# A gated convolution mixer and a ternary feed-forward block on eight cores: all mixers ahead of all feed-forward parts, with turned rows in two buffers

### What is the reference?

```python
def reference(x, W_in, conv_w, conv_b, W_out, w_gate, w_up, w_down):   # x (8, 4096, 1024)
    # mixer
    a, g = split(layernorm(x) @ W_in, 2)               # W_in (1024, 4096)
    y = silu(causal_depthwise_conv4(a * sigmoid(g), conv_w) + conv_b)
    x = x + y @ W_out                                  # W_out (2048, 1024)
    # feed-forward, int8 activations (per token), ternary weights (per tensor)
    h = layernorm(x)
    p = silu(bitlinear(h, w_gate)) * bitlinear(h, w_up)   # w_gate, w_up (4096, 1024)
    return x + bitlinear(p, w_down)                    # w_down (1024, 4096)

def bitlinear(x, w):
    s = 127 / max|x| per row;   xq = clip(round(x * s), -128, 127) / s
    k = 1 / mean|w|;            wq = clip(round(w * k), -1, 1) / k
    return xq @ wq.T
```

### Which lines change?

The order of the stages becomes IN, OUT for all 8 tiles and then G, D for all 8 tiles. The turned rows of LayerNorm 1 get two buffers (tiles by turns); the one that is free in the feed-forward half holds the turned quantised rows. LayerNorm 2 of the tile before and LayerNorm 1 of the tile to come are cut into steps of one block that stand beside the groups of IN; only the normalising of two blocks and the adding of the rows are left in OUT. The sums over the feed-forward weights and their quantising are spread one piece per group over IN 1 to 3 and IN 4 to 6. The first LayerNorm goes block by block, with one fewer input block and two staged weight pieces ahead of it in the queues instead of eight. In G the last two slabs go token block by token block, so that the scale of a block's products is known while other blocks are still computed; ScalarE then scales the products and VectorE only clips them, and D takes its units in the order in which they are ready.

```diff
-LEAD = 4
-NSTG = 8
+NSTG = 6
+G_UNITS = [(j, b) for j in range(6) for b in range(4)] + [(j, b) for b in range(4) for j in (6, 7)]
+D_UNITS = [(s, b) for b in range(4) for s in (0, 1)] + [(s, b) for s in (2, 3) for b in range(4)]
 def schedule(nt):
-    lead = min(LEAD, nt)
-    order = []
-    for t in range(lead):
-        order += [("IN", t), ("OUT", t)]
-    rest = [(k, t) for t in range(lead, nt) for k in ("IN", "OUT")]
-    for f in range(nt):
-        order.append(("G", f))
-        if rest:
-            order.append(rest.pop(0))
-            if rest and f == nt - 2:
-                order.append(rest.pop(0))
-        order.append(("D", f))
-    return order
+    return [(k, t) for t in range(nt) for k in ("IN", "OUT")] + [(k, t) for t in range(nt) for k in ("G", "D")]
...
+    n = (nt - 2) // 2
     plan = {}
-    for units, kind in ((one, "sum"), (two, "val")):
-        n = len(units)
-        for i, (st, t, u) in enumerate(units):
-            key = (st, t, u if st == "IN" else 0)
-            take = [(kind, k) for k in range(i * 48 // n, (i + 1) * 48 // n)]
-            plan.setdefault(key, []).extend(take)
+    for kind, tiles in (("sum", range(1, 1 + n)), ("val", range(1 + n, nt - 1))):
+        units = [(t, g) for t in tiles for g in range(16)]
+        for i, unit in enumerate(units):
+            m = len(units)
+            plan[unit] = [(kind, k) for k in range(i * 48 // m, (i + 1) * 48 // m)]
...
+LN2_IN = {0: (("S", 0), ("S", 1)), 1: (("S", 2), ("S", 3), ("V", 0)), 2: (("M", 0),), 3: (("M", 1),),
+          4: (("M", 2),), 5: (("M", 3), ("R", 0)), 6: (("Q", 0),), 7: (("Q", 1),), 8: (("Q", 2),),
+          9: (("Q", 3),)}
+LN2_G = {1: (("S", 0),), 3: (("S", 1),), 5: (("S", 2),), 7: (("S", 3), ("V", 0)), 10: (("M", 0),),
+         12: (("M", 1),), 14: (("M", 2),), 16: (("M", 3), ("R", 0)), 18: (("Q", 0),), 20: (("Q", 1),),
+         22: (("Q", 2),), 24: (("Q", 3),)}
+LN1_IN = {10: (("S", 0),), 11: (("S", 1),), 12: (("S", 2),), 13: (("S", 3), ("V", 0)), 14: (("N", 0),),
+          15: (("N", 1),)}
+SQRT2_IN, SQRT2_G, SQRT1_IN = 2, 9, 14
...
-    SW_AFTER = ("IN", 2) if lead >= 3 else (("IN", 1) if nt > 1 else ("IN", 0))
+    SW_AFTER = ("IN", (nt - 2) // 2)
...
-    yh = A("yh", [128, 16 * T], BF16)
-    yl = A("yl", [128, 16 * T], BF16)
-    xth = A("xth", [128, 8 * T], BF16)
-    xtl = A("xtl", [128, 8 * T], BF16)
-    qt = A("qt", [128, 8 * T], BF16)
+    E = A("E", [128, 2 * 2048], F32)
+    EI = E.bitcast(I32)
+    lnb = A("lnb", [128, 1024], F32)
+    lnI = lnb.bitcast(I32)
+    X = A("X", [128, 32 * T], BF16)
...
+    for t in range(nt):
+        if t + 1 < nt:
+            for b in range(4):
+                w_add("LN1", t + 1, b)
         for b in range(4):
-            w_add("LN1", t, b)
+            w_add("OUT", t, b)
+        for g in range(16):
+            if t:
+                for step, b in LN2_IN.get(g, ()):
+                    if step == "Q":
+                        plan_q(t - 1, b)
+            if t + 1 < nt:
+                for step, b in LN1_IN.get(g, ()):
+                    if step == "N":
+                        plan_n(t + 1, b)
+            for kind, k in plan.get((t, g), ()):
+                if kind == "val":
+                    h_add("val", k)
+                    jobs.append(("VAL", k))
+        if t + 1 < nt:
+            plan_n(t + 1, 2)
+            plan_n(t + 1, 3)
+        else:
+            jobs.append(("QT", 0))
         for b in range(4):
...
+        for i, (s, b) in enumerate(D_UNITS):
+            h_add("pq", f, s, b)
+            jobs.append(("PQ", f, s, b))
+            if i == 9 and f + 1 < nt:
+                jobs.append(("QT", f + 1))
+        for b in range(4):
+            jobs.append(("D", f, b))
...
+    def xt(t, part, c):
+        o = (t % 2) * 16 * T + part * 8 * T + c * T
+        return X[:, o:o + T]
+    def xt_turned(t, part, b):
+        return bass.AP(X, (t % 2) * 16 * T + part * 8 * T + b * 128, [[32 * T, 128], [T, 8], [1, 128]])
+    QT0 = (nt % 2) * 16 * T
...
+                for u, (j, b) in enumerate(G_UNITS):
+                    pr = u % 4
+                    if b == 0:
+                        slab_wait(n0 + j)
+                    e.wait_ge(v_pair[pr], base[st][pr] + u // 4)
+                    for c in range(8):
...
+                for s, b in D_UNITS:
+                    if b == 0:
+                        slab_wait(n0 + s)
+                    e.wait_ge(*h_val("pq", t, s, b))
+                    if s == 0:
+                        e.wait_ge(v_pair[b], base[st][b])
...
+        def normalise(t, b):
+            n = w_use[("LN1", t, b)]
+            v.sync()
+            v(e.tensor_scalar(w_ap(n), w_ap(n), mv1[:, 2 * b:2 * b + 1], rr1[:, b:b + 1],
+                              Alu.subtract, Alu.mult))
+            h_free("xh", t, b)
+            v.sync()
+            v(e.tensor_copy(h_ap("xh", t, b), w_ap(n)))
+            h_free("xl", t, b)
+            v.sync()
+            v(e.tensor_tensor(h_ap("xl", t, b), w_ap(n), h_ap("xh", t, b), Alu.subtract), v_xl)
+        def ln1(t, slot):
+            for step, b in LN1_IN.get(slot, ()):
                 n = w_use[("LN1", t, b)]
-                w_wait(n)
-                stats(n, b, st1, mv1)
-            variance(mv1, va1, v_var1)
-            e.wait_ge(a_rt1, t + 1)
-            v(e.reciprocal(rr1[:], rt1[:]))
-            v.sync()
-            for b in range(4):
-                n = w_use[("LN1", t, b)]
-                v(e.tensor_scalar(w_ap(n), w_ap(n), mv1[:, 2 * b:2 * b + 1], rr1[:, b:b + 1],
-                                  Alu.subtract, Alu.mult))
-                h_free("xh", t, b)
-                v.sync()
-                v(e.tensor_copy(h_ap("xh", t, b), w_ap(n)))
-                h_free("xl", t, b)
-                v.sync()
-                v(e.tensor_tensor(h_ap("xl", t, b), w_ap(n), h_ap("xh", t, b), Alu.subtract), v_xl)
-            v.sync()
+                if step == "S":
+                    w_wait(n)
+                    stats(n, b, st1, mv1)
+                elif step == "V":
+                    v.sync()
+                    v(e.tensor_scalar(va1[:], bass.AP(mv1, 1, [[8, 128], [2, 4]]), EPS, None, Alu.add), v_var1)
+                else:
+                    if b == 0:
+                        e.wait_ge(a_rt1, 4 + t)
+                        v(e.reciprocal(rr1[:], rt1[:]))
+                    normalise(t, b)
+        def ln1_first():
+            for b in range(5):
+                if b < 4:
+                    w_wait(w_use[("LN1", 0, b)])
+                    stats(w_use[("LN1", 0, b)], b, st1, mv1)
+                    v.sync()
+                    v(e.tensor_scalar(va1[:, b:b + 1], mv1[:, 2 * b + 1:2 * b + 2], EPS, None, Alu.add), v_var1)
+                if b:
+                    e.wait_ge(a_rt1, b)
+                    v(e.reciprocal(rr1[:, b - 1:b], rt1[:, b - 1:b]))
+                    normalise(0, b - 1)
...
+        def pq(f, s, b):
+            e.wait_ge(a_pq, 16 * f + D_UNITS.index((s, b)) + 1)
+            h_free("pq", f, s, b)
+            v(e.tensor_scalar(h_ap("pq", f, s, b), PI[:, b * 4096 + s * 1024:b * 4096 + (s + 1) * 1024],
+                              -128.0, 127.0, Alu.max, Alu.min), v_pq)
+        def product_rows(f, b):
+            c = slice(4 * f + b, 4 * f + b + 1)
+            m, q = amp[:, b:b + 1], kq[:, b:b + 1]
+            v.sync()
+            v(e.tensor_reduce(m, mxp[:, 8 * b:8 * b + 8], axis=AX, op=Alu.max))
...
+        def gate_unit(t, st, u):
+            j, b = G_UNITS[u]
+            pr = u % 4
+            s_ = (sg, sy)[u % 2]
+            e.wait_ge(p_pair[pr], base[st][pr] + u // 4 + 1)
...
-        ln1(0)
+        ln1_first()
...
+                    if t:
+                        ln2(t - 1, LN2_IN.get(g, ()))
+                    if t + 1 < nt:
+                        ln1(t + 1, g)
+                    vals((t, g))
...
-                if f is not None:
-                    pq_rows(f)
                 if t + 1 < nt:
-                    ln1(t + 1)
-                if f is not None:
-                    for m in range(16):
-                        pq(f, m)
-                vals(("OUT", t, 0))
-                ln2(t, st)
+                    normalise(t + 1, 2)
+                    normalise(t + 1, 3)
+                add_rows(t, st)
...
+                for u in range(32):
+                    gate_unit(t, st, u)
+                    if t == 0:
+                        ln2(nt - 1, LN2_G.get(u, ()))
+                    if u >= 26:
+                        pq(t, *D_UNITS[u - 26])
+                    if G_UNITS[u][0] == 7:
+                        product_rows(t, G_UNITS[u][1])
+                for s, b in D_UNITS[6:]:
+                    pq(t, s, b)
...
+        def pq(f, i):
+            s, b = D_UNITS[i]
+            src = slice(b * 4096 + s * 1024, b * 4096 + (s + 1) * 1024)
+            e.wait_ge(v_rows, 4 * f + b + 1)
```

(215 more changed lines are left out.)

131 lines of the change are left out of this document (24 added, 107 removed).

### What does the profiler show before the change?

The page is one execution under the profiler, slowest core; times in us unless marked ns, Lnnn a source line. Parts: engine busy times, 40 slices in busy tenths (PEclk is TensorE's granted clock), DMA queues, the critical chain, the costliest instruction groups (busy, mean ns, idle before and its releaser), DMA issues.

```text
span 3644.6 us, 41521 instructions; the slowest of 8 cores (3546.8 to 3644.6 us)
## 1 busy us (share of the span) xinstructions
PE 3323.0 (91%) x15174; PEld 1505.4 (41%) x15362; DVE 1739.6 (48%) x2814; ACT 592.7 (16%) x721; POOL 162.0 (4%) x294
## 2 busy tenths in 40 slices
PE   2999996985799299999899999969999999999998
PEld 0444442442344144444344444424444444444443
DVE  2775643550674446524434733343562453473334
ACT  0231340320343111111011102001110101110020
POOL 0000000000000000000000000000000000000000
PEclk9999998997899699999999999989999999999999
DMA  6678689669999725434942632883353295262533
GB/s 191 202 231 274 241 293 175 237 188 142 283 292 262 194 71 139 125 117 96 202 152 90 154 105 103 121 191 116 113 142 127 81 208 173 82 150 103 166 107 81
DMA packets 330346, 594.18 MB, mean 163 GB/s; under 512 B 247200, under 2 KB 247200, under 8 KB 277920
## 3 DMA queue, kind: packets, MB, share of 16 engines
q0 software_dynamic: 41472, 302.01, 25.7%
q1 hardware_dynamic: 271392, 163.66, 23.5%
q10 hardware_dynamic: 17280, 125.84, 11.0%
HBM read 453.03 MB, written 79.69 MB: 146 GB/s over the span
## 4 chain that ended last, share of the span: by engine, by line
PE 80%; SPq 10%; DMA 5%; DVE 3%; issue 1%; ACT 0%; DVEq 0%; ACTq 0%
PE pb L400 12%; PE pb L354 12%; PE pb L385 12%; PE pb L387 12%; PE pb L355 12%; PE pb L353 12%; SPq L848 9%; PE pb L369 7%; DMA P<-H 1%; DMA convb_s<-convb 1%; DMA xth<-H 1%; DMA xtl<-H 1%; SPq L866 1%; DMA wf<-H 1%; SPq L823 1%
## 5 line engine op out<-in xcount | busy, mean ns | idle before, releaser
L353 PE MATMUL pb<-xth,R 128*128 128x512 bf16 x2004 | 762.7, 381 | 175.6 <-DMA xtl<-H 104.7
L385 PE MATMUL pb<-R,qt 128*128 128x512 fp8e4 x2048 | 777.6, 380 | 64.4 <-DMA qt<-q 64.4
L387 PE MATMUL pb<-R,qt 128*128 128x512 fp8e4 x2048 | 777.1, 379 | 0.0
L354 PE MATMUL pb<-xtl,R 128*128 128x512 bf16 x2008 | 764.1, 381 | 2.3
L355 PE MATMUL pb<-xth,R 128*128 128x512 bf16 x2008 | 764.1, 381 | 2.1
L369 PE MATMUL pb<-R,yh 128*128 128x512 bf16 x2003 | 521.4, 380 | 4.1 <-DVE wt_a L592 1.7
L400 PE MATMUL pb<-R,P 128*128 128x512 fp8e4 x2048 | 448.8, 382 | 59.6 <-DMA P<-H 43.4
L353 PEld LDWEIGHTS pb<-xth,R 128*128 128x128 bf16 x2048 | 200.8, 98 | 417.6 <-issue 177.5
L400 PEld LDWEIGHTS pb<-R,P 128*128 128x128 bf16 x2048 | 201.3, 98 | 306.3 <-issue 68.3
L385 PEld LDWEIGHTS pb<-R,qt 128*128 128x128 bf16 x2048 | 200.3, 98 | 307.4 <-issue 65.9
L369 PE MATMUL pb<-R,yl 128*128 128x512 bf16 x1005 | 301.1, 380 | 1.0
(11 more groups left out here) (71 smaller groups left out, 1951.5 us busy)
## 6 DMA issues: line engine op xcount, KB each, us to landing
R<-wm POOLq DMA_DIRECT2D x168, 1024.0 KB, 6.3
P<-wf ACTq DMA_DIRECT2D x96, 1024.0 KB, 11.9
R<-wf POOLq DMA_DIRECT2D x96, 1024.0 KB, 5.5
W<-x SPq DMA_DIRECT2D x64, 512.0 KB, 6.3
P<-wm ACTq DMA_DIRECT2D x24, 1024.0 KB, 7.2
wm<-R POOLq DMA_DIRECT2D x24, 1024.0 KB, 5.5
xr<-W SPq DMA_DIRECT2D x32, 512.0 KB, 6.3
W<-xr SPq DMA_DIRECT2D x32, 512.0 KB, 6.0
```

The lines of the kernel that those rows point to most:

```text
L353: e.matmul(bank, wh, xh, start=(c == 0), stop=False)
L354: e.matmul(bank, wh, xl, start=False, stop=False)
L385: e.matmul(pb[2 * b][:], lt, ring8(n0 + j, c * 512, 512), start=(c == 0), stop=(c == 7))
L387: i = e.matmul(pb[2 * b + 1][:], lt, ring8(n0 + j, 4096 + c * 512, 512), start=(c == 0), stop=(c == 7))
```

### How fast was the old version?

| quantity | value |
| --- | --- |
| time, median of 3 | 3626.34 us (3609.46 to 4066.66) |
| profiled execution | 3646.14 us, span of its slowest core 3644.6 us |
| spans of the 8 cores | 3546.8 to 3644.6 us |
| TensorE busy | 3323.0 us (91%) |
| VectorE busy | 1739.6 us (48%) |
| ScalarE busy | 592.7 us (16%) |
| DMA | 594.18 MB, mean 163 GB/s |
| first matmul starts | 72.25 us |
| granted TensorE clock, mean | 0.968 (slowest core), 0.980 (fastest core) |

### What happened to the run time?

The edit saved 3.8% of the run time.

The changed kernel takes 3483.23 us (median of 4, from 3469.37), and 0.9615 times the kernel before, with an interval of 0.9529 to 0.9701. The forecast was 3407 us and a range of 3380 to 3455: the direction was right, the time lies above the range. Some executions run several per cent longer, with a lower granted clock on the cores of one die (0.85 against 0.996 in the changed kernel's longest); the ratios and the times of the experiments leave them out, and in that way the changed kernel takes 3476.8 us.

A forecast was written before the change was run, and what follows sets the result against it. The prediction took TensorE's 15,360 matmuls to bound the kernel: a floor of about 3339 us, plus 48 us at the start, 10 for weight sums and 10 ending the first OUT, gave 3407 us, range 3380 to 3455.

The forecast's parts named there:

- waits for turned products in D: TensorE's 43.4 us of waits for turned products go, since a block is quantised while others compute.
- the first matmul: Kernel start: with about 4 MB loaded ahead of VectorE's constant, first matmul at 48 us instead of 72.2.
- the first G: TensorE's 64.4 us wait for turned quantised rows goes, as tile 0's are ready long before.
- The floor: TensorE's span less its waits, 3644.6 - 305.5, about 3339 us; the change adds or removes no matmul.
- The wait behind the adding of the rows: TensorE's 68.8 and 16.2 us go, since VectorE has only two blocks to normalise ahead of it.
- VectorE start at 17 us: Kernel start: VectorE starts at 17 us instead of 36.60, with about 4 MB ahead of a small constant.
- The small terms: Some 10 us for weight sums (8.0 before); perhaps 10 us ending the first OUT, low parts made ahead of normalising.
- The rival: Each OUT's four transposes need 120 us of its 83; seven stalls of about 37 us, some 3665 us; slower given 0.02.

### Why the direction was right and the time outside the range

The changed kernel took 3476.8 us where 3407 us was forecast, in a range of 3380 to 3455 us. Two terms of the forecast's sum failed: the waits for turned products in D, put at nothing, were 36.0 us, and the first matmul, put at 48 us, came at 71.1 us.

**Main cause of the gain.** Before, the 48 feed-forward weight pieces were quantised partly in bursts of twelve in two OUT stages. VectorE clips a piece in 1.23 us, but each clip writes into a slot of H, the buffer that it shares with the rows to be turned, and the slots come free only when the transposes land. VectorE's timeline of the kernel before, in such an OUT:

```profile
835.05 1.23 DVE L470 TENSOR_SCALAR H<-P 128x2048 fp8e4<-128x2048 int32 x1 [12.57 <-DMA xth<-H]
...
881.80 1.23 DVE L470 TENSOR_SCALAR H<-P 128x2048 fp8e4<-128x2048 int32 x1 [40.77 <-DMA xth<-H]
899.39 1.23 DVE L470 TENSOR_SCALAR H<-P 128x2048 fp8e4<-128x2048 int32 x1 [16.36 <-DMA xtl<-H]
```

The adding of the rows and LayerNorm 2 stood behind the burst, so TensorE waited 68.8 us at the next IN, and the other burst made up part of the 64.4 us at the first G. With one piece per group of IN both waits are gone. With the two bursts alone put back into the changed kernel it took 3610.2 us, 1.0014 times the kernel before (0.9964 to 1.0063), with 105.3 us of waiting behind the adding of the rows on its slowest core: the whole gain was lost.

**The floor.** The prediction took TensorE's work as fixed and subtracted the waits. This held to about a microsecond: the span less the waits was 3337.4 us before and 3338.7 us after on the slowest cores, and 3335.7 and 3331.3 us on average over the eight.

**The wait behind the adding of the rows, and the first G.** The prediction said that both go. They went. It gave a wrong reason for the first, the number of blocks to be normalised: with both LayerNorms put back whole into OUT the changed kernel took 3490.7 us against 3476.8 us, and no wait behind the adding of the rows came back at an IN. It had seen that the pieces leave OUT, but used this only against the possibility that the transposes stay slow. That the waits went is thus right with the wrong cause. For the first G, the kernel before with its pieces kept out of OUT still waited 36.6 to 38.2 us there; that part went with the new order, where the turned rows of tile 0 are long ready.

**Waits of D.** The prediction set them to zero, as a block is quantised while others compute. This step failed: they were 36.0 us on the slowest core. Quantising block by block did what it should: without it each of the eight D began with 8 to 9 us of waiting, and the kernel took 3545.1 us, though part of that came with a lower granted clock on four cores. What was overlooked is that the change puts the four transposes for the next G ahead of D's last six. With those four moved into the G before, into the free half of the buffer, D's waits fell to 2.3 us at most on any core and the time to 3443.0 us. The 43.4 us before had also been read too simply. Of them 34.1 us were one wait, in which a transpose took 34.79 us to land and the quantising stood behind it for its slot of H:

```profile
2360.68 34.79 DMA P<-H
```

```profile
2410.83 57.79 PE L400 MATMUL pb<-R,P 128*128 128x512 fp8e4 x256 [34.11 <-DMA P<-H]
```

Only 9.3 us were a D that came directly behind its G, which is what quantising beside other blocks takes away; on six of the eight cores this was all.

**The first matmul.** The prediction had VectorE start at 17 us, which was right (18.33), and the first matmul at 48 us, which was wrong (71.1). It counted the load ahead of the small constants, and not what the pieces, now asked for at 32 us, would do to the transposes. While the 4 MB are in flight one transpose holds the queue for 22.85 us. With the pieces asked for only when the turned rows had landed, the first matmul came at 50.2 to 59.4 us on the eight cores, 55.5 us on average against 70.4 us. So the pieces cost some 15 us; the 7.5 us that still lie above 48 stay open. The time fell by only 4 us with this, as the waits in D were longer in that run. The Trainium skill, "DMA: Bandwidth & Descriptors", section "Issuing engines are not separate DMA queues", says that DMAs started by different engines run on the same 16 DMA engines and interleave. The trace agrees: the pieces come from ScalarE's queue, the transposes from SyncE's, and the one delays the other by these 15 us.

**The small terms.** Tile 1 began 16.3 us late where 10 was said, for low parts of the weights made ahead of the normalising; the trace shows these, and behind them a transpose that took 24.88 us to land. The weight sums cost 13.1 us where 10 was said. With the two large misses, 23.1 us at the start and 36.0 us in D, and these, 6.3 and 3.1 us, the forecast of 3407 us becomes 3475.5 us; the span is 3475.2.

**The rival.** The prediction's strongest way to a slower kernel was that the transposes left in each OUT stay slow and stall seven tiles by some 37 us each. Long transposes did occur, and tile 1 began 10.0 to 23.2 us late on six of the eight cores, but after tile 1 no tile start waited on the slowest core, and on the others the longest such wait was 16.4 us. Even with both LayerNorms back in OUT, and so all eight transposes, the cores waited 6.7 us on average behind the first tile.

**What order and buffers are worth.** The new order puts every D directly behind its G, which costs about 55 us of waits per core unless products are quantised block by block; with that, it takes the 37 us at the first G away and gives the weight pieces six IN stages to spread over. With the pieces kept out of OUT in the kernel before, and five tiles instead of four through the mixer ahead of the first G, but the order otherwise as it was, the time was 3524.9 us, about half of the gain. The LayerNorm steps with the second buffer were worth some 14 us, too little to be clear of the noise.

### What carries over to other kernels?

Subtract the waits of the slowest core from its span, and price a change by which of them it removes; then list what each moved transfer will now share a queue or the engines with, as a wait set to zero was the larger miss here. Work that fills spare time should stand in single pieces beside groups, not as a burst ahead of the step that frees the bottleneck's buffers. In a queue that works in order, ask where a transfer for the next stage stands against those for this one.

### What did the runs show of the hardware?

How long a DMA transpose of one 128-row block holds its queue varies in the changed kernel from 1.24 to 31.70 us, a factor of 26, and its landing from 3.4 to 51.5 us. The 64 transposes of LayerNorm rows on the slowest core, as the view of their line gives them (ns on the queue, then us to landing):

```profile
L890 SPq DMA_TRANSPOSE X<-H x64: 1237/2100/31695, 25.2 to 1791.2; - x64
DMA to landing us min/median/max: 3.4/7.4/51.5
```

The 128 of D land after 3.9 us in the median and 28.7 us at the longest. In the first tile the longest hold of the eight transposes was 15.9 to 23.6 us on the eight cores; with the four loads of 1 MB asked for after them it was 2.7 to 5.5 us. The mean DMA load does not show this: the changed kernel moved 171 GB/s on average.
